# A shorter setup and a re-ordered first feed-forward part in an eight-core hybrid layer kernel

### What is the reference?

```python
for l in range(2):                            # mamba
    xc, z = split(in_proj(x)); u = silu(conv4(xc) + cb)
    dt, B, C = split(x_proj(u)); dt = softplus(dt_proj(dt) + dt_b)
    h = exp(dt * A) * h + (dt * u) * B        # along the tokens, 16 states
    y = ((h * C).sum(n) + u * Dskip) * silu(z)
    x = layer_norm(out_proj(y)) + x
...
logits = xt @ Ws + bs                         # feed-forward
topk_w, topk_idx = top_k(logits, 2); topk_w = softmax(topk_w)
h = silu(xt @ Wg[e]) * (xt @ Wu[e])           # F = 344 per expert
out = sum_e combine[:, e] * (h @ Wd[e])
```

### Which lines change?

In the setup the taps are loaded second, the tap rows are made ahead of the first transposes, and the idle matmuls (8, 10 and 6) become none, none and 3. One ScalarE table load moves from behind the first SiLU to ahead of the first softplus. `mixed_select` is filled by one copy instead of eight. VectorE makes the first `dtu` product and the drive of the first state itself; GpSimd's first drive keeps the second state. The first gate goes ahead of the last state sum, and its waits on the scans move to the first up. The norm powers on GpSimd go ahead of the low part of their step, the fills for the attention go from step 3 to step 8, and the attention weights' split is spread over steps 7 to 10. The mixed experts' rows are packed 16 per expert into each block, the last with padding, so that all six blocks have the same combine rows: these are made once for the three mixed steps.

```diff
 MIXED = -(-E_ * REST // P)
+SHARE = P // E_
 ...
         ("m", 3): ((0, "pe_out", 2), (4, "pe_fx", 0), (5, "pe_logits", 0), (6, "pe_ct", 0),),
-        ("f", 0): ((0, "pe_out", 3), (3, "pe_fx", 1), (4, "pe_logits", 1), (6, "pe_ct", 1),),
+        ("f", 0): ((0, "pe_out", 3), (3, "pe_fx", 1), (4, "pe_logits", 1), (7, "pe_ct", 1),),
 ...
                    (7, "act_cc", 0),),
-        ("f", 0): ((3, "act_fx", 1), (4, "act_route", 1), (7, "act_cc", 1), (9, "act_att_weights"),),
+        ("f", 0): ((3, "act_fx", 1), (5, "act_route", 1), (7, "act_att_weights", 0), (8, "act_cc", 1),
+                   (8, "act_att_weights", 1), (9, "act_att_weights", 2),),
 ...
         ("f", 0): ((-0.5, "dve_yg", 3), (0, "dve_post", 3), (1, "dve_stream", 3), (1, "dve_ffn_norm", 1),
-                   (2, "dve_ffn_normed", 1), (3, "dve_fx", 1), (4, "dve_route_a", 1), (4.5, "dve_route_b", 1),
-                   (8, "dve_cc", 1), (10, "dve_att_weights"),),
+                   (2, "dve_ffn_normed", 1), (3, "dve_fx", 1), (4, "dve_route_a", 1), (5.5, "dve_route_b", 1),
+                   (9, "dve_cc", 1), (9, "dve_att_weights"), (10, "dve_att_small"),),
 ...
                    (6.5, "pool_lo_split", 10),),
-        ("f", 0): ((0.5, "pool_post", 3), (1.5, "pool_ffn_norm", 1), (3, "pool_att_fills"),),
-        ("f", 1): ((2.5, "pool_att_norm", 0), (4.5, "pool_qk", 0, 0), (5.5, "pool_qk", 0, 1), (5.5, "pool_qk", 0, 2),
+        ("f", 0): ((-0.5, "pool_post", 3), (0.5, "pool_ffn_norm", 1), (8, "pool_att_fills"),),
+        ("f", 1): ((1.5, "pool_att_norm", 0), (4.5, "pool_qk", 0, 0), (5.5, "pool_qk", 0, 1), (5.5, "pool_qk", 0, 2),
 ...
         ("a", 5): ((0, "pool_ffn_norm", 2),),
-        ("f", 2): ((3.5, "pool_ffn_norm", 3),),
+        ("f", 2): ((2.5, "pool_ffn_norm", 3),),
 ...
         cc = sb("combine_split", [P, 2, C], F32R)
-        sel8, selm = sb("expert_select", [P, E_], F32R), sb("mixed_select", [P, MIXED * P], F32R)
+        sel8, selm = sb("expert_select", [P, E_], F32R), sb("mixed_select", [P, P], F32R)
 ...
             e.activation(sz[:, k % 2, :], s1.bank[:], ACT.Silu).then_inc(sz_done, 1)
-            e.preload_act_table_set("natural_log_exp_and_others")
+            if k:
+                e.preload_act_table_set("natural_log_exp_and_others")
 ...
             e.activation(first_decay[:], first_decay[:], ACT.Exp).then_inc(first_decay_done, 1)
+
+        def dve_first_drive(e):
+            e.wait_ge(dt_done, 1)
+            e.tensor_tensor(dtu[:, 0], dt[:, 0], u[:, 0], ALU.mult).then_inc(dtu_done, 1)
+            e.wait_ge(dtu_done, 1)
+            e.wait_ge(bcopy_done, 1)
+            over_h = bsb[:, 0, 0].rearrange("p (o t) -> p o t", o=1).to_broadcast([P, H, C])
+            e.tensor_tensor(state[:, 0], dtu[:, 0], over_h, ALU.mult).then_inc(first_drive, 1)
 ...
             else:
-                e.tensor_tensor(pair, over_n, over_h, ALU.mult).then_inc(drive_done, 1)
+                rows = slice(1 if g == 0 else 0, 2)
+                e.tensor_tensor(pair[:, rows], over_n[:, rows], over_h[:, rows], ALU.mult).then_inc(drive_done, 1)
 ...
             e.wait_ge(exp_done, q + 1)
-            if i == 0:
+            if q == 0:
+                e.wait_ge(first_drive, 1)
+            elif i == 0 or q == 1:
 ...
                     e.wait_ge(set_dve, SET_DVE)
-                    e.wait_ge(cmul_done, UNITS * PAIRS)
                     e.wait_ge(bcopy_done, UNITS * PAIRS)
-                    e.wait_ge(scan_done, UNITS * NS)
 ...
             t, p = divmod(g, FP)
-            wait(e, s1_done, g)
+            if p <= E_:
+                wait(e, s1_done, g)
+            if g == 0:
+                e.wait_ge(cmul_done, UNITS * PAIRS)
+                e.wait_ge(scan_done, UNITS * NS)
 ...
                 m = e.matmul(CB[:, 0:C], sel8[:, p:p + 1].to_broadcast([P, P]), cc[:, t % 2, :], start=True, stop=True)
-            else:
-                for i in range(2):
-                    at = (2 * (p - E_) + i) * P
-                    m = e.matmul(CB[:, i * C:(i + 1) * C], selm[:, at:at + P], cc[:, t % 2, :], start=True, stop=True)
-            m.then_inc(cb_done, 1)
+            elif p == E_:
+                m = e.matmul(CB[:, 0:C], selm[:], cc[:, t % 2, :], start=True, stop=True)
+            if p <= E_:
+                m.then_inc(cb_done, 1)
 ...
             e.wait_ge(silu_done, g + 1)
-            e.wait_ge(cb_done, g + 1)
-            if p < E_:
-                rowsp = CB[:, 0:C].rearrange("p (o t) -> p o t", o=1).to_broadcast([P, 2, C])
-            else:
-                rowsp = CB[:].rearrange("p (o t) -> p o t", o=2)
+            e.wait_ge(cb_done, (E_ + 1) * t + min(p, E_) + 1)
+            rowsp = CB[:, 0:C].rearrange("p (o t) -> p o t", o=1).to_broadcast([P, 2, C])
 ...
-        def act_att_weights(e):
+        def act_att_weights(e, part):
             e.wait_ge(ld_att, 16 * ATT_LOADS)
-            e.activation(qkh[:], raw_qk, ACT.Copy).then_inc(att_hi, 1)
-            e.activation(vh[:], raw_v, ACT.Copy).then_inc(att_hi, 1)
-            e.activation(fix[:], raw_fix, ACT.Copy).then_inc(att_hi, 1)
+            dst, src = ((qkh, raw_qk), (vh, raw_v), (fix, raw_fix))[part]
+            e.activation(dst[:], src, ACT.Copy).then_inc(att_hi, 1)
 ...
         def dve_att_weights(e):
+            e.wait_ge(att_hi, 1)
+            e.tensor_tensor(qkl[:], raw_qk, f32(qkh[:]), ALU.subtract).then_inc(att_setup, 1)
+
+        def dve_att_small(e):
             e.wait_ge(att_hi, 2)
-            e.tensor_tensor(qkl[:], raw_qk, f32(qkh[:]), ALU.subtract).then_inc(att_setup, 1)
 ...
         A_LOADS, B_LOADS, ATT_LOADS = 1, 3, 5
-        SET_DVE, SET_POOL = 1 + 1 + 3 + 2 + 2 + L * H + E_, 6
+        SET_DVE, SET_POOL = 1 + 1 + 3 + 2 + 2 + L * H + 1, 6
 ...
             sp.dma_start(X[:, 0:SC, :], tok[:, 0:SC, :]).then_inc(ld_x[0], 16)
+            sp.dma_start(tap_row, taps[0:1, :]).then_inc(ld_taps[0], 16)
 ...
             every = lambda l: taps[l:l + 1, :].to_broadcast([P, TAPS])
-            sp.dma_start(tap_row, taps[0:1, :]).then_inc(ld_taps[0], 16)
 ...
             h = Steps(PLACES["pe"], steps)
+            pe_tap_rows(e)
             e.wait_ge(ld_id, 16)
-
-            pe_idle(e, 8)
             pe_xT(e, 0)
-            pe_tap_rows(e)
 ...
             pe_z(e, 0)
-            pe_idle(e, 10)
 ...
             pe_xp(e, 0)
-            pe_idle(e, 6)
+            pe_idle(e, 3)
 ...
                 h.run(e, M(k), j)
+            pe_gate(e, 0)
 ...
                     i = early_scores(g)
-                    pe_gate(e, g)
+                    if g:
+                        pe_gate(e, g)
 ...
             act_bc(e, 0)
+            e.preload_act_table_set("natural_log_exp_and_others")
 ...
-            for ex in range(E_):
-                e.tensor_copy(selm[:, ex * REST:(ex + 1) * REST], f32(sel8[:, ex:ex + 1]).to_broadcast([P, REST])).then_inc(set_dve, 1)
+            e.tensor_copy(selm[:].rearrange("p (x r) -> p x r", r=P // E_),
+                          f32(sel8[:]).rearrange("p (x o) -> p x o", o=1).to_broadcast([P, E_, P // E_])).then_inc(set_dve, 1)
 ...
             dve_dt(e, 0)
+            dve_first_drive(e)
 ...
             e.wait_ge(ld_b, 16 * B_LOADS)
-            pool_dtu(e, 0)
 ...
         own = w[:, :, :2 * P].reshape(E_, P, 2, P).transpose(0, 2, 1, 3).reshape(2 * E_, P, P)
-        rest = np.zeros((P, MIXED * P), np.float32)
-        rest[:, :E_ * REST] = w[:, :, 2 * P:].transpose(1, 0, 2).reshape(P, E_ * REST)
-        return np.concatenate([own, rest.reshape(P, MIXED, P).transpose(1, 0, 2)])
+        rest = np.zeros((E_, P, MIXED * SHARE), np.float32)
+        rest[:, :, :REST] = w[:, :, 2 * P:]
+        rest = rest.reshape(E_, P, MIXED, SHARE).transpose(2, 1, 0, 3).reshape(MIXED, P, P)
+        return np.concatenate([own, rest])
 ...
     wd = m["ffn_Wd"]
-    rest_d = np.zeros((MIXED * P, D), np.float32)
-    rest_d[:E_ * REST] = wd[:, 2 * P:].reshape(E_ * REST, D)
-    down = np.concatenate([wd[:, :2 * P].reshape(2 * E_, P, D), rest_d.reshape(MIXED, P, D)])
+    rest_d = np.zeros((E_, MIXED * SHARE, D), np.float32)
+    rest_d[:, :REST] = wd[:, 2 * P:]
+    rest_d = rest_d.reshape(E_, MIXED, SHARE, D).transpose(1, 0, 2, 3).reshape(MIXED, P, D)
+    down = np.concatenate([wd[:, :2 * P].reshape(2 * E_, P, D), rest_d])
```

More of the change, by code:

```diff
@@ L398, in build @@
         repb_done, repc_done, bcopy_done, exp_done = (sem(n) for n in ("repb_done", "repc_done", "bcopy_done", "decay_done"))
-        a0_done, first_decay_done, carry_done, mult_done, drive_done, scan_done, cmul_done, nsum_done = (sem(n) for n in (
-            "a0_product_done", "first_decay_done", "carry_done", "drive_product_done", "drive_done", "scan_done", "cmul_done", "nsum_done"))
+        a0_done, first_decay_done, carry_done, mult_done, drive_done, first_drive, scan_done, cmul_done, nsum_done = (sem(n) for n in (
```

(3 more changed lines are left out.)

### What did one profiled run look like?

One profiled execution on the slowest core, in us unless ns is written; L12 is line 12 of the kernel. 1 busy time (PEld: TensorE's weight loads), 2 busy tenths in 40 slices (PEclk: granted clock), 3 DMA queues, 4 the chain that ended last, 5 costly groups with the idle time before them and its releaser, 6 DMA issues. The chain is left out here.

```text
span 387.9 us, 5540 instructions; the slowest of 8 cores (380.2 to 387.9 us)
## 1 busy us (share of the span) xinstructions
PE 319.8 (82%) x1864; PEld 238.2 (61%) x1864; DVE 262.8 (68%) x550; ACT 205.0 (53%) x410; POOL 198.2 (51%) x196
## 2 busy tenths in 40 slices
PE   5974988688689866668769778899989999899995
PEld 4562654464346443335769677776656557799994
DVE  1516869897898789996784766746858513686662
ACT  2167597569657865532426434335535446535552
POOL 3009966986986489950554444442431000624553
PEclk9995898999989899959989999996965659989998
DMA  7500200110120011000400000000000000000000
GB/s 154 153 2 0 83 0 0 41 43 0 42 60 23 0 41 41 0 2 0 132 6 0 3 0 3 0 3 0 2 1 2 1 2 0 2 3 0 15 2 14
DMA packets 4448, 8.44 MB, mean 22 GB/s; under 512 B 442, under 2 KB 1978, under 8 KB 4420
## 3 DMA queue, kind: packets, MB, share of 16 engines
q1 hardware_dynamic: 4420, 8.09, 7.7%
HBM read 7.83 MB, written 0.26 MB: 21 GB/s over the span
## 5 line engine op out<-in xcount | busy, mean ns | idle before, releaser
L953 POOL TENSOR_TENSOR hidden_lo<-hidden,hidden_hi 128x512 fp32r<-128x512 f32 x44 | 56.6, 1287 | 106.0 <-ACT hidden_hi L932 106.0
L669 DVE TENSOR_TENSOR_SCAN drive_then_state<-bank,drive_then_state 128x512 f32<-128x512 f32 x64 | 75.4, 1209 | 5.8 <-POOL drive_then_state L661 5.2
L624 ACT ACTIVATE bank<-dt,a_neg 128x255 f32<-128x255 f32 x128 | 55.3, 466 | 37.5 <-DVE drive_then_state L669 37.2
L603 PE MATMUL bank<-state_c,ident 128*128 128x512 f32 x128 | 68.7, 658 | 1.9 <-DVE state_c L677 1.9
L580 PE MATMUL bank<-bc_split,row_select 128*128 128x256 f32 x128 | 41.7, 417 | 30.6 <-DVE state_c L677 26.3
L580 PEld LDWEIGHTS bank<-bc_split,row_select 128*128 128x128 f32 x128 | 23.0, 206 | 51.8 <-DVE state_c L677 30.7
L932 ACT ACTIVATE hidden_hi<-hidden 128x512 fp32r<-128x512 f32 x44 | 27.8, 631 | 50.0 <-PE bank L885 49.9
L866 PE MATMUL bank<-ffn_xT_hi,ffn_w_hi 128*128 128x256 f32 x176 | 52.0, 295 | 0.0
L868 PE MATMUL bank<-ffn_xT_lo,ffn_w_hi 128*128 128x256 f32 x176 | 50.2, 285 | 0.0
L867 PE MATMUL bank<-ffn_xT_hi,ffn_w_lo 128*128 128x256 f32 x176 | 50.2, 285 | 0.0
L944 DVE TENSOR_TENSOR silu_gate<-silu_gate,bank 128x512 f32<-128x512 f32 x44 | 30.1, 684 | 22.9 <-ACT silu_gate L927 22.8
(11 more groups left out here) (188 smaller groups left out, 621.2 us busy)
## 6 DMA issues: line engine op xcount, KB each, us to landing
ffn_w_raw<-in_wffn SPq DMA_DIRECT2D x11, 384.0 KB, 3.2
w_in<-in_win SPq DMA_DIRECT2D x2, 256.0 KB, 5.3
w_in_taps<-in_taps SPq DMA_DIRECT2D x1, 512.0 KB, 9.6
probs_T<-in_wqk SPq DMA_DIRECT2D x1, 512.0 KB, 3.9
row_params<-in_rows SPq DMA_DIRECT2D x1, 388.0 KB
probs_T<-in_fixed SPq DMA_DIRECT2D x1, 384.0 KB, 5.1
stream<-in_x SPq DMA_DIRECT2D x2, 128.0 KB, 4.1
w_out<-in_wout SPq DMA_DIRECT2D x1, 256.0 KB
```

What stands on the lines that cost most here:

```text
L603: m = e.matmul(Y[:], ident[:], hc[:, g % 2, i, :], start=(j == 0 and i == 0), stop=(j == PAIRS - 1 and i == 1))
L624: m = e.activation(DECAY[q % 3][:, hh * C + 1:(hh + 1) * C], dt[:, k % 2, hh, 1:], ACT.Exp, scale=aneg[:, n:n + 1])
L669: e.tensor_tensor_scan(row_, DECAY[q % 3][:], row_, 0.0, ALU.mult, ALU.add).then_inc(scan_done, 1)
L953: e.tensor_tensor(hl[:, g % 2, :], hf[:, g % 3, :], f32(hh_[:, g % 2, :]), ALU.subtract).then_inc(lo_done, 1)
```

### How fast was the old version?

| | us |
|---|---|
| timed runs, median of 3 | 391.93 (388.06 to 392.09) |
| the profiled execution | 389.72 |
| its span on the slowest core (core 2) | 387.9 (cores 380.2 to 387.9) |
| TensorE busy | 319.8 (82%) |
| VectorE busy | 262.8 (68%) |
| ScalarE busy | 205.0 (53%) |
| GpSimd busy | 198.2 (51%) |

### What did the forecast say?

VectorE was taken to bound the kernel through the mamba stage, TensorE the feed-forward part. Savings of 7 + 0.9 + 1.3 + 1 + 2 = 12.2 us from 391.9 gave about 380 us, range 375 to 386.

### Did it help?

New time over old: 0.940, so faster.

The changed kernel took 366.8 us (median of three runs, 366.15 to 367.71). A fourth, at 382.7 us, had the four cores of one die at a lower clock than the others; such runs are left out of every number here. Its ratio to the kernel before (390.85 us, the median of four runs) is 0.940, with an interval of 0.932 to 0.947.

What follows compares the result with a forecast made beforehand.

Steps and rivals of the forecast that it cites:

- Setup, 7 us net: Start to first scans: earlier taps, no warming and VectorE's own first drive, less slower clock and table load, save 7 us.
- The gains it listed: In the setup: convolution start 3.9 us, x_proj 2.1, third warming group 0.6, VectorE's second pair about 2.4 sooner.
- The missing warming matmuls: In the setup: convolution and small products may run more at 1.2 GHz, costing 1 to 2.5 us.
- VectorE to run back to back: Mamba stage: VectorE sets the pace with scans and products from 32.21 us on, so setup savings should reach the end.
- First gate, 0.9 us: Start of the feed-forward part: the first gate moved ahead of the last wait gives 0.9 us.
- Norm powers moved ahead of the low parts, 1.3 us: Feed-forward part: power stands behind a 1.29 us low part, TensorE then waits 2.21 us; moving it gives 1.3 back.
- Spread fills and weights, 1 us: Feed-forward part: spreading the fills and the weights gives perhaps 1 us.
- Mixed rows, 2 us: Feed-forward mixed steps: 20 of 24 mixed patterns go, 0.12 us issue each, 2.4, partly hidden under waits: 2 us.
- The rival, that TensorE would stay slow without warming and the later steps eat the rest, at 394 us: Setup and early ffn: TensorE at 1.2 GHz, other waits, loads and low parts eat gains: 394 us; no separate chance.

### Why was the prediction right in its way and wrong in its size?

The prediction said 380 us, the kernel took 366.8. **The main cause of the measured gain** is the order of side work in the feed-forward parts. With the side work of the first feed-forward unit put back as before, the kernel took 373.7 us, 6.9 more. With only the two norm powers of the second and third unit put back it took 374.5 us, 7.7 more. In the mean of the cores' spans these two are 7.6 and 6.1 us of the 22 between the kernel before (384.0 to 384.6) and after (362.5); by stages (from the starts of the same instructions in two traces) the three units gained 6.0, 3.2 and 3.5 us. With the old setup alone it took 372.4 us, 5.6 more (6.2 in the mean span), which is the second cause. For the feed-forward parts the forecast had 5.2 us; the stages there gained 14.5.

- **Setup, 7 us net: right in sum, in part by luck.** The last scan comes 7.8 us sooner. The gains it listed were well read: 9.0 us against 9.2 up to the first scan, with the convolution 4.2 us sooner (3.9 forecast). Two steps erred against each other. The missing warming matmuls were to cost 1 to 2.5 us; the convolution took 5.2 us in the median with and without them. And the forecast took VectorE to run back to back from the first scan on, so that the whole gain reaches the end. It was busy 33.3 of 40 us there already before (40 to 80 us), and 1.4 us are given back between the first and the last scan, where VectorE waits 2.04 us for a drive of GpSimd. With the old setup this stretch is 143.6 us again instead of 145.0.
- **First gate, 0.9 us: right.** From the last scan to the first hidden product 6.8 became 6.0, and it is 6.0 on nearly all cores of every kernel that has this edit. It was not put back alone.
- **Norm powers moved ahead of the low parts, 1.3 us: the step that failed.** The power is GpSimd's small work that makes a norm's scale from its moments. The forecast read one place, in the first unit, though the diff moves four powers, and priced it with the low part's own 1.29 us. For the place it read that was near: the first unit's two powers put back cost 0.9 us up to its 9th product. It put nothing for the second and the third unit. In the third, before the change, the low part in front of the power is itself waiting for `hidden_hi` (1.40 us), so the power came 3.1 us behind its moments; VectorE, in order, stood still 2.52 us, TensorE ran dry 2.47, and on four of eight cores its clock fell afterwards. Putting the powers of these two units back cost 2.5 us at each place and 4.0 where the clock fell too; that is 2.9 and 3.1 us by stage, 6.1 in the mean span and 7.7 in time.
- **Spread fills and weights, 1 us: mis-sized too.** The weights in one lump again cost 3.1 us in their stretch. The whole old table of the first unit costs 6.0 us. Up to its 9th product powers alone cost 0.9 us, fills alone 1.1, and the whole table 5.1, of which about 1.9 is the clock that falls behind the longer wait. Rows of before showed that wait (core 2):

```profile
195.43 1.81 POOL L996 MEMSET v_padded<- 128x2048 f32 x1
195.44 1.83 DVE L809 CAST top_index_f<-top_index 128x4 f32<-128x4 uint32 x1
...
198.03 1.41 DVE L840 SCALAR_TENSOR_TENSOR combine<-combine,top_weight 128x8 f32<-128x8 f32 x2
...
200.09 0.39 PE L913 MATMUL bank<-combine_split,expert_select 128*128 128x256 f32 x1 [3.27 <-DVE silu_gate L944]
```

  TensorE waited 3.27 us, behind a cast of 128x4 held up beside the memset and a second routing instruction held up beside a low part. The forecast had not read them. With the fills alone put back the cast took 2.29 us, but TensorE waited 1.01 us behind it, as the rest of the routing stands a step later there. That the early fills, the late powers and the routing have to meet for the full cost is the likely reading and not shown: the kernel before with only powers and fills moved took 20.3 us for this stretch instead of 25.9 with the routing where it was, and no run had powers and fills late with the routing moved.
- **Mixed rows, 2 us: right.** Made anew in each step they cost 1.6 us in the cores' mean span and about 2 by stages.
- **The rival, that TensorE would stay slow without warming and the later steps eat the rest, at 394 us: did not happen.** Of the setup's 9.2 us 1.4 were eaten.

Not settled is the attention part. Its code is the same in all these kernels, but it took 59.0 to 75.5 us by core, with the clock low for 7 to 58 us; with the first unit's two powers put back, which made the kernel 6.2 us slower, it was this part that took 5.2 us more. Why an earlier change shifts how long the clock is low there was not tried. A part of each single difference in time, some microseconds, is therefore this and not the edit; the stages are the firmer ground. In the mean span the costs of the setup, of the two tables and of the mixed rows (6.2, 13.7 and 1.6 us) add up to 21.5 of the 22 us, though each holds some of the attention part's shift.

### What carries over to other kernels?

Where an engine works in order, price a small instruction by all that stands in front of it, with that instruction's own waits, and by the engines that wait for it in turn: here a power of 0.94 us behind a low part of 1.29 us was worth 2.5 us at each of two places, 4.0 where the limiting engine's clock fell behind the wait, and 0.9 for two powers together in the first unit. Read every place that a diff touches, not one as a sample, and list the idle time of the limiting engine there. Spread side work that stands in one queue with the main loop or slows it from beside, and test moves that look separate together as well as singly.

### What did the runs show of the hardware?

VectorE and GpSimd can hold each other up on SBUF: a cast of 128x4 took 1.83 us beside a memset of 1.81, against 0.15 to 0.17 us where it was not held up, and two norm applications took 1.53 to 1.66 us beside a low part, against 0.60 alone. Each ends within 0.1 us of GpSimd's instruction. The other way round, a low part that started 0.1 us behind VectorE's subtraction `w_qk_lo` (1.22 us) took 2.26 us instead of 1.29. Not every pair does so: VectorE's scans, which read one operand from PSUM, took 1.20 to 1.23 us with and without GpSimd beside them. The Trainium skill, page "Trainium Architecture — The Big Picture", section "What this means for kernel authors", says of the port pair that the two share: "it's an exclusive lock (not a bandwidth split)". For the pairs that hold each other up the traces agree: the one that starts second is held up for nearly the whole length of the other.

Every clock record of these traces says 1.00 or 0.50, 2.4 or 1.2 GHz; a mean between them is a stretch that holds both. The clock fell after stretches in which TensorE had little to do: in the setup before (24 to 28 us, busy 2.22 of 4) and in the third unit before (338 to 342, busy 1.72 of 4). The Trainium skill, page "TensorE: Matmul & The Clock Gate", section "What's actually happening", has these two levels, the lower as the default that activity releases; the setup, which starts at the lower rate and leaves it under work, and these two falls agree. It does not explain the attention part: there, with the first unit's two powers put back, TensorE was counted busy for 72.97 of 76 us and its clock still averaged 0.62, which I had not expected. The part's time goes with the time at the lower clock: 59.0 us with 6.8 us low, 65.0 with 27.3, 68.5 with 37.5, 71.8 with 42.7 and 75.5 with 58.0.
